# Value-projection tiles issued inside the layer-norm loop instead of after it

**Profiler page.** How to read it: one execution, slowest core, us unless ns; L and a number is a source line. 1 busy time by engine, 2 the same in 40 slices (tenths; PEclk the granted TensorE clock), 3 DMA queues, 4 the chain that set the end, 5 groups by cost and what they waited for, 6 DMA issues and landing times.

```text
span 5877.8 us, 69532 instructions; the slowest of 8 cores (5860.7 to 5877.8 us)
## 1 busy us (share of the span) xinstructions
PE 5209.3 (89%) x23360; PEld 2278.7 (39%) x23360; DVE 1553.5 (26%) x2353; ACT 929.7 (16%) x1781; POOL 149.0 (3%) x145
## 2 busy tenths in 40 slices
PE   2398788676675999999999999999999999999998
PEld 1143333222232444444444444444444444444443
DVE  2301444322212232222232222232222332222322
ACT  4612444455400000000000000000000000000000
POOL 0000000000000000000000000000000000000000
PEclk9999999888887999999999999999999999999999
DMA  5232334211263534353534353534353534353532
GB/s 138 89 61 43 56 54 55 56 37 45 56 117 56 85 66 86 65 86 65 87 65 86 65 86 65 86 65 86 65 86 65 86 65 86 65 86 65 87 65 79
DMA packets 302408, 427.80 MB, mean 73 GB/s; under 512 B 105985, under 2 KB 263682, under 8 KB 296962
## 3 DMA queue, kind: packets, MB, share of 16 engines
q0 software_dynamic: 241872, 335.68, 35.2%
q10 hardware_dynamic: 54674, 45.72, 2.5%
q1 hardware_dynamic: 5536, 41.94, 2.1%
HBM read 729.65 MB, written 29.36 MB: 129 GB/s over the span
## 4 chain that ended last, share of the span: by engine, by line
PE 68%; DVE 1%; issue 0%; DVEq 0%; DMA 0%; ACT 0%; ACTq 0%; POOLq 0%; SPq 0%
PE PB L862 23%; PE PB L802 23%; PE PB L832 23%; DVE gated L845 0%; DMA gateb<-gate 0%; DVEq L141 0%; DVE tk_mx L734 0%; DVE tk_keep L738 0%; PE PB L707 0%; DVE tk_w L742 0%; DVEq L163 0%; DVE wrt L754 0%; ACT tk_p L720 0%; DVE tk_p L728 0%; DVE tk_s L717 0%
## 5 line engine op out<-in xcount | busy, mean ns | idle before, releaser
L862 PE MATMUL PB<-wd_bf,gated 128*128 128x512 bf16 x6144 | 1331.2, 379 | 41.3 <-DVE gated L845 41.3
L802 PE MATMUL PB<-xn_own,wg_bf 128*128 128x512 bf16 x6144 | 1332.4, 379 | 0.0
L832 PE MATMUL PB<-xn_own,wu_bf 128*128 128x512 bf16 x6144 | 1331.3, 379 | 0.0
L872 DVE SCALAR_TENSOR_TENSOR resid<-PB,wrt,resid 128x512 f32<-128x512 f32 x1024 | 769.2, 751 | 600.8 <-PE PB L862 600.8
L862 PEld LDWEIGHTS PB<-wd_bf,gated 128*128 128x128 bf16 x6144 | 598.8, 98 | 773.7 <-issue 56.2
L845 DVE TENSOR_TENSOR gated<-PB,silu_g 128x512 bf16<-128x512 f32 x384 | 265.7, 692 | 2385.3 <-PE PB L832 2385.3
L802 PEld LDWEIGHTS PB<-xn_own,wg_bf 128*128 128x128 bf16 x6144 | 601.5, 98 | 725.4 <-issue 1.6
L832 PEld LDWEIGHTS PB<-xn_own,wu_bf 128*128 128x128 bf16 x6144 | 601.2, 98 | 724.9
L814 ACT ACTIVATE silu_g<-PB 128x512 bf16<-128x512 f32 x384 | 229.2, 597 | 3707.0 <-PE PB L802 3707.0
L263 PE MATMUL PB<-identb,xn_tmp 128*128 128x128 bf16 x384 | 100.9, 265 | 204.2 <-DVE xn_tmp L250 155.2
L378 PE MATMUL PB<-xn_seq,wkh 128*128 128x512 bf16 x1024 | 264.3, 417 | 0.7
(11 more groups left out here) (73 smaller groups left out, 1474.8 us busy)
## 6 DMA issues: line engine op xcount, KB each, us to landing
wg_bf<-wgu POOLq DMA_DIRECT2D x32, 3072.0 KB, 21.2
wu_bf<-wgu POOLq DMA_DIRECT2D x32, 3072.0 KB, 21.3
wd_bf<-wdn POOLq DMA_DIRECT2D x32, 3072.0 KB, 20.1
xstage<-x_seq SPq DMA_DIRECT2D x16, 1024.0 KB, 4.8
vw_buf<-wqkvT POOLq DMA_DIRECT2D x4, 2048.0 KB, 20.9
xstage<-x_own SPq DMA_DIRECT2D x8, 1024.0 KB, 4.9
vscr<-vstage ACTq DMA_DIRECT2D x64, 128.0 KB, 2.0
wqh<-wqkvT POOLq DMA_DIRECT2D x16, 512.0 KB, 7.2
```

The costliest lines, as they stand in the source:

```text
L802: r = eng.matmul(out=pp[:], lhsT=wg_bf[:, k * FI + j * P: k * FI + (j + 1) * P], rhs=xn_own[:, k * TOWN + tg * 512: k * TOWN + tg * 512 + ...
L832: r = eng.matmul(out=pp[:], lhsT=wu_bf[:, k * FI + j * P: k * FI + (j + 1) * P], rhs=xn_own[:, k * TOWN + tg * 512: k * TOWN + tg * 512 + ...
L862: r = eng.matmul(out=pD_[m][:], lhsT=gated[:, k * TOWN + tb * P: k * TOWN + (tb + 1) * P], rhs=wd_bf[:, k * D + m * 512: k * D + (m + 1) * ...
L872: v = em("vector", lambda e_, tb=tb, m=m, e=e: e_.scalar_tensor_tensor(out=resid[:, tb * D + m * 512: tb * D + (m + 1) * 512], in0=pD_[m][ ...
```

**Old kernel.**

| what | value |
|---|---|
| time, median of 2 runs | 6092.26 us (5991.91 to 6192.62) |
| profiled execution, its time | 5879.42 us |
| its span, slowest core | 5877.8 us (cores 5860.7 to 5877.8) |
| mean granted PE clock of the cores | 0.967 to 0.969 |
| PE busy in the span | 5209.3 us (89%) |
| ACT busy, DVE busy | 929.7 us (16%), 1553.5 us (26%) |
| value-projection matmuls (L290), 1024 of them | 224.3 us busy, 382 ns mean |
| transposes (L263), 384 of them | 100.9 us busy, 204.2 us idle before them |
| PE busy in 60 us of the layer-norm loop (120 to 180 us) | 23.09 us, granted clock 1.00 |

**Computes.**

```python
xn = _layernorm(x, axis=-1)                       # x: (4, 2048, 2048)
x = x + _L0_attn_ref(xn, W_qkv, W_o) + _L0_ffn_ref(xn, gate, gate_up, down)

# attention: 16 heads of 128
qkv = jnp.einsum('btc,oc->bto', xn, W_qkv)        # q, k and v
q, k = rope(q), rope(k); q, k = _rms_norm(q), _rms_norm(k)
attn = softmax(causal(q k^T / sqrt(128)))
attn_y = einsum(attn v) W_o^T
# experts: 32, top 4, every expert computed for every token, weighted sum
```

**Change tried.** The code of one value tile becomes a function. The layer-norm loop calls it once at the end of each block: for group 0 with blocks 0 to 15, then for group 1 with token blocks 0 to 7 while the own blocks are normalized. The loop behind issues the other 40 tiles (8 of group 1, all of groups 2 and 3). Number and shape of the instructions stay the same.

```diff
+    def emit_v_tile(og, tc):
+        par = og & 1
+        idx = v_idx[0]
+        v_idx[0] += 1
+        ppar = idx & 1
+        pp = PB[2 + ppar]
+
+        def v_mms(eng, tc=tc, par=par, pp=pp):
+            r = None
+            for k in range(KD):
+                r = eng.matmul(
+                    out=pp[:],
+                    lhsT=xn_seq[:, k * TSEQ + tc * P: k * TSEQ + (tc + 1) * P],
+                    rhs=vw_buf[:, par * KD * 512 + k * 512:
+                               par * KD * 512 + (k + 1) * 512],
+                    start=(k == 0), stop=(k == KD - 1))
+            return r
+        w = [("s_wrdy", vw_rdy[og]), ("s_act", chunk_act[tc]),
+             ("s_act", vst_guard[ppar])]
+        pe = em("tensor", v_mms, wait=w, inc="s_pe")
+        slot = idx & 1
+        wv = [("s_pe", pe)]
+        if idx >= 2:
+            wv.append((f"s_vs{slot}", 16 * (idx // 2)))
+        vst_guard[ppar] = em(
+            "scalar", lambda e, ppar=ppar, pp=pp:
+            e.copy(out=vstage[:, ppar * 512:(ppar + 1) * 512], in_=pp[:]),
+            wait=wv, inc="s_act", writes=(f"vstg{ppar}",))
+        em("scalar", lambda e, tc=tc, og=og, ppar=ppar: e.dma_start(
+            out=vscr_d[tc, :, og * 512:(og + 1) * 512],
+            in_=vstage[:, ppar * 512:(ppar + 1) * 512]),
+            inc=f"s_vs{slot}", reads=(f"vstg{ppar}",))
+        return pe
...
         tp_last = cnt["s_pe"]
         chunk_act.append(cnt["s_act"])
+        if i < NTS:
+            v_early[(0, i)] = True
+            vw_pe[0] = emit_v_tile(0, i)
+        else:
+            v_early[(1, i - NTS)] = True
+            vw_pe[1] = emit_v_tile(1, i - NTS)
     xn_all_act = cnt["s_act"]
...
     for og in range(4):
-        par = og & 1
         if og >= 2:
             stream_vw(og)
         for tc in range(NTS):
...
-        vw_pe[og] = cnt["s_pe"]
+            if (og == 0 or og == 1) and v_early.get((og, tc)):
+                continue
+            vw_pe[og] = emit_v_tile(og, tc)
```

More of the change, by code:

```diff
@@ L214, in build_nc @@
     stream_vw(1)
+    vst_dma = {}
+    vst_guard = [None, None]
+    v_idx = [0]
+    def emit_v_tile(og, tc):
[30 more added lines that the diff above has]
+        return pe
+    v_early = {}
     x_rdy, ln_done, chunk_act = [], [], []
@@ L273, in build_nc @@
         chunk_act.append(cnt["s_act"])
+        if i < NTS:
[4 more added lines that the diff above has]
+            vw_pe[1] = emit_v_tile(1, i - NTS)
     xn_all_act = cnt["s_act"]
-    vst_dma = {}
-    vst_guard = [None, None]
     for og in range(4):
-        par = og & 1
         if og >= 2:
```

**After the run.** New time over old: 1.0136, so slower.

The changed kernel takes 1.0136 times as long as the kernel before, with a 95% interval of 1.0118 to 1.0154. On the 5878 us of the kernel before that is 69 to 91 us more. The medians of all runs (6364.95 us before, 6112.94 us after) also hold executions in which a die ran at a lower granted clock, so the ratio compares undisturbed runs alone. The profiled execution took 5961.1 us against 5879.42 us, and its span is 5959.5 us on core 7 against 5877.8 us on core 0.

What follows compares the result with a forecast made beforehand. The layer-norm loop was taken as a serial ring through in-order ACT, the experts as untouched. Loop +170 us less 83 us dense gave +87, leaned to +65; the likeliest time was 6140 us, range 5950 to 6260.

Steps and rivals of the forecast that it cites:

- The serial ring: Layer-norm loop through in-order ACT, about 11.1 us a block; a value tile lengthens it instead of filling PE's idle time.
- What a tile costs in the dense stage: Dense value projection behind the loop: 3.45 us a tile from copy to copy, about 83 us for the 24 removed.
- The slow pace of PE in the loop: PE at about half pace after the sparse loop: a tile there adds about 7.1 us, 24 times 170 us.
- The sum: Loop's added 170 us against the dense stage's saved 83 us: +87 us at PE's slow pace.
- the discount on the sum: Whole kernel: leaned to the slow pace with a few tiles better, +65 us (1.1%) instead of +87 us.
- the price at full pace: Loop tile with PE at full pace: 2.87 + 1.00, about 4 us including the handover; sum about +13 us.
- The chance of slower by over 2%: Every loop tile slow plus handovers of 24 times 1.5 us: +123 us, about 6215 us; chance 0.22.

**Why the prediction was right about the mechanism, and where its sizes were off.**

**Main cause.** The change makes the kernel slower because ACT, which takes its instructions in order, holds the value tile's copy in front of the next block's square. Each tile so lengthens a serial ring, the chain square, normalization, transposes, copies and next square, instead of filling PE's idle time: a block took 17.86 us instead of 11.08, 163 us more over 24 blocks, while the value projection behind the loop (the dense stage) lost only 83 us. With only the ACT copy and transfer moved behind the next block's square, Ln and Exp, and the tiles left in the loop, the ring fell from 17.86 to 13.67 us a block, the query projection behind the value projection began 98.3 us earlier than in the changed kernel and 24.3 us earlier than in the kernel before, and the kernel took 0.9987 of the time before (0.9936 to 1.0038) instead of 1.0136. Of the 6.62 us that a tile added to a block, 5.54 us were ACT's wait for the tile's matmuls. The Trainium skill, page "PSUM — Partial Sum Buffer", section "Engine vs sequencer instructions", says that ScalarE's queue is a strict FIFO. The trace agrees: after the change the square begins only 1.09 us after the tile's copy has begun, and that copy stood 6.79 us in front of it, waiting for PE.

**The serial ring** was forecast, and it is there: PE's idle time in front of the transposes stayed (204.2 us before, 227.4 us after), so none of it was used. With ACT's part of a tile moved back it fell to 127.2 us.

**What a tile costs in the dense stage**, 3.45 us from copy to copy and 83 us for the 24 that were moved, was right: the dense tiles of the changed kernel stand 3.45 us apart as well.

**The slow pace of PE in the loop** was inferred from one tile, the first of the dense stage, for which ACT waited 6.06 us where later ones had 2.87. It is right in kind: after the change the granted clock reads 0.50 at the start of a tile and rises near its end. The Trainium skill, page "TensorE: Matmul & The Clock Gate", section "Part 1: The HAM clock gate", says that the throttled clock is the default and that activity releases it. The trace agrees: behind 5.76 us of idle time and a block's transposes the clock is at its lower level, and it rises while the tile's matmuls run. The size was in part luck. All 24 tiles at 6.06 us gave the prediction +87 us, and the waits came out at 4.68 to 6.79 us with a mean of 5.54. But 6.06 us was one reading from core 0, the longest of the eight cores; on core 1 of the same execution the same tile cost 4.50 us:

```profile
311.15 0.58 ACT L307 CAST vstage<-PB 128x512 bf16<-128x512 f32 x1 [4.50 <-PE PB L290]
```

**The sum.** A tile added ACT's wait of 5.54 us and 1.08 us from its copy's start to the next square, for 24 tiles 159 us (the ring itself grew by 24 x 6.78, 163 us). The dense stage lost 24 x 3.45, 83 us, and its first tile, now behind a busy PE, waits 2.87 us instead of 6.06, which takes another 3 us. That makes +73 us, or +77 us by the ring, and the first query matmul indeed begins 73.6 to 74.1 us later. Of the remaining 8 of the 81.7 us between the spans, core 0 shows 4.5 us between that matmul and the experts; no run isolates the cause of these 8 us.

**The step that failed is the discount on the sum, and the price at full pace towards which it leaned.** The prediction's own sum at the slow pace was +87 us. It took a tile in a loop at full clock as about 4 us and the sum there as +13 us, leaned from +87 towards it, to +65 us, "with a few tiles better", and put only +48 us into its time (6140 us on a median of 6092.26). The runs gave little of that discount: the query projection began 74 us later, the spans differ by 82 us, and the ratio of 1.0136 is 80 us on 5878. The price at full pace was too low as well. It had taken the 2.87 us that ACT idles in the dense stage as the wait for a tile's matmuls. But there ACT copies the previous tile for 0.58 us while the matmuls already run; in a serial ring the whole length of the matmuls counts, and the handover with it. With matmuls on constants added to the changed kernel, so that PE stayed busy, a tile's sixteen matmuls took 3.61 us and ACT waited 3.83 us on average, to which 1.08 us of copy, issue and gap come. That is 4.91 us a tile, 118 us for 24, and by the same sum an estimated +32 us where the prediction had +13.

**The share of the slow pace.** By these waits it is 24 x 1.71, 41 us. Of them 28.7 us were seen at the query projection of the kernel with the added matmuls, which took about 9 us back in the loop (0.38 us a block) and 4 us at the first dense tile (a wait of 6.75 us against 2.87).

**The chance of slower by over 2%** was put at 0.22 on the ground of further handover cost. Handover and gap came out small, 0.25 us from the last copy to PE and 1.09 us from copy to square, and the interval ends at 1.0154.

**What was not the cause.** Contention: while a slow tile runs, the windows show no other engine of the core busy and a DMA share of 0.00, and with PE kept busy the same matmuls took 3.61 us instead of 6.40. The slow pace by itself: it has the share given above, but with only ACT's copy and transfer moved back the granted clock still read 0.68 in the loop, and the whole loss was gone.

**What to carry to other kernels.**

Here the idle time of one engine was filled only when the consumer of the added work stood late enough in another engine's order. When moving producers into a loop, put the copy out of PSUM behind the next iteration's critical instructions; in this kernel that order alone was worth 98 us. Price an inserted chain by its whole length and handovers, not by another engine's idle time in a pipelined stage (a wait of 2.87 us against 3.83 us here, at the same clock), and by the clock of the place it moves to.

**What the runs showed of the hardware that was not expected.**

The granted clock read 1.00 in the kernel before at a place where only 7 matmuls ran in 3 us against 16 six microseconds later. In the changed kernel the same sparse loop reads 0.64 to 0.74 in windows of 60 us from 60 to 480 us, with 4 to 5 matmuls in 1.5 us at 0.50. In the kernel before it was the count of matmuls, and not that reading, that told the pace.

The waits after the change came in a pattern of three blocks for most of the loop (6.77, 5.69, 5.28, then 6.62, 5.75, 5.26 us); in the two tiles whose windows are shown, the clock's rise falls at a different place within the tile. In the last blocks, the waits settled at 4.7 to 5.0 us with blocks 17.0 to 17.2 us apart. No run here explains that.
